# Moving the skewed loads of a relative-position attention from SyncE's queue to ScalarE's

## The chip, the cores and the metric

The kernel runs on all 8 cores of one Trainium2 chip. A core has TensorE (PE in the profile; PEld is its loading of weights), VectorE (DVE), ScalarE (ACT), GpSimd (POOL) and SyncE (SP), which work on queues of their own and meet at semaphores. Matrix products land in PSUM banks of 128 x 512 words, the rest of the data stands in SBUF, and 16 DMA engines a core move data between SBUF and HBM. A DMA is issued by an instruction on the queue of SyncE or ScalarE; the queue goes on while the data move, and a semaphore tells when they have landed. The metric is the device time of the slowest core in microseconds (us).

## The reference

A batch of 64 sequences of 256 frames with 128 channels goes through a convolution over 5 frames, a batch norm over all sequences, ReLU, an attention with relative positions, and a last normalised stage. What bears on this case is the attention:

```python
q_u = (q + pos_bias_u).transpose(0, 2, 1, 3)
q_v = (q + pos_bias_v).transpose(0, 2, 1, 3)
matrix_bd = jnp.matmul(q_v, p.transpose(0, 1, 3, 2))
matrix_bd = rel_shift(matrix_bd)[:, :, :, :T] * scale
scores = jnp.matmul(q_u, k.transpose(0, 1, 3, 2)) * scale + matrix_bd
attn = jax.nn.softmax(scores.astype(jnp.float32), axis=-1).astype(x.dtype)
out = jnp.matmul(attn, v)
```

with 8 heads of 16 channels, T = 252 frames, and `rel_shift` moving row t of the position scores by t places, so that each query meets the positions relative to itself. Each core computes the attention of its own 8 sequences.

## The kernel before

The kernel has three blocks in turn. `stats_block` forms the moments of the batch norm from all 64 sequences, `project_block` makes queries and keys, and `attend_block`, which the change touches, does the rest, from 162 us of the profiled execution on.

`attend_block` works in **steps**: N = 64, each a pair of sequences for one head and one half of the 256 query frames. Four steps (HALF_STEPS) make a **half**, of which there are 16 (HALVES). The skew of `rel_shift` is made by memory: TensorE multiplies queries and positions in **groups** of 16 frames (`raw`, line 1131, 8 groups a half, 128 in all) into a PSUM bank; ScalarE or VectorE copies the group to `raw_sb` (`copy_raw`, lines 1266 and 1332); four groups make a **chunk** c, 2 chunks a half, 32 in all, which SyncE stores in one DMA to `scratch_scores` in HBM (`store_raw`, line 1045). `load_bd` (line 1057) reads the scores of half h back with a row pitch that is one element short, which skews them, into one of 4 buffers `bd`, as two DMAs of half the sequences each.

In a step n TensorE computes the content scores into `s_p` (line 1165) and, two by two, the groups 24 + 2n and 25 + 2n of a later half; in some steps it also places a tile of keys (line 1149). VectorE adds `bd` and finds the maximum (`add_positions`, line 1348), ScalarE takes two exponentials (`exps`, line 1280), VectorE inverts the sums, GpSimd scales (line 1111), TensorE transposes the weights (line 1194) and, two steps on, multiplies them with the values (line 1212).

The order of ScalarE in a step is written out: the copies of the step's two groups, the copy of a key tile if there is one, then `exps(n)`. The groups share three PSUM banks (`raw_p`), so that TensorE can write a group only when the one three places before has been copied. Groups 0 to 23 are computed ahead of step 0, with keys, queries and values between them (the list `early`). So chunk c is copied at the latest in step 2c - 11, half h in step 4h - 9, and half h is used from step 4h on.

The order of SyncE is written out too: it stores the chunks in turn; behind the first chunk of half h it issues both loads of half h - 1, each after waiting until both chunks of that half have landed; behind the second chunk it sometimes reloads query stacks (`load_queries`, three DMAs on line 122). While SyncE waits, nothing behind it is issued. `raw_sb` has 6 slots; the copies of chunk c wait for the landing of chunk c - 6.

Of the kernel before, what the change touches and what calls it, by code (L numbers as in the profile page):

```python
# [23 lines left out]
QUERIES, KEYS, RAW = 0, 1, 2  # L24
# [4 lines left out]
def wait(engine, semaphore, value):  # L29

    if value > 0:
        engine.wait_ge(semaphore, value)


def dram(ap, offset, pattern):
    return bass.AP(tensor=ap.tensor, offset=offset, ap=pattern)
# [829 lines left out]
def attend_block(nc, s, movers, ident, eps, wv_sb, bv_rows, wo_sb, bo_rows, xn_t, parts, v_sb, p_stack, q_stack, k_stack, q_loaded,  # L866
# [4 lines left out]
    HALVES = 2 * s.H  # L871
    HALF = s.GROUPS // 2
    HALF_STEPS = s.B // 2
    FIRST = 2 * HALF + 2 * s.CHUNK
    CHUNKS = HALF // s.CHUNK
# [17 lines left out]
    with ExitStack() as ctx:  # L893
# [63 lines left out]
        def half_of(m):  # L957
            pair, rest = divmod(m, 4)
            return 2 * pair + rest % 2, rest // 2
# [78 lines left out]
        @block.sync  # L1038
        def _(sp):
            def store_raw(c):  # L1040
                wait_copied(sp, s.CHUNK * (c + 1))
                half, i = divmod(c, CHUNKS)
                head, a = half_of(half)
                i += CHUNKS * a
                sp.dma_start(dram(scratch, head * scratch.shape[1] + s.CHUNK * i * s.group_step(),
                                  [[s.PITCH, s.WROWS], [s.group_step(), s.CHUNK], [1, s.STORED]]),
                             raw_sb[:, c % RAW_SLOTS, :, :]).then_inc(raw_stored[c % RAW_SLOTS], 16)

            def load_bd(half, part):
                head, a = half_of(half)  # L1050
                for c in range(CHUNKS * half, CHUNKS * (half + 1)):
                    sp.wait_ge(raw_stored[c % RAW_SLOTS], 16 * (c // RAW_SLOTS + 1))

                wait(sp, s_summed, 2 * HALF_STEPS * (half - 3))
                query = s.B * s.PITCH - 1
                first, end = s.B // 2 * part, s.B // 2 * (part + 1)
                sp.dma_start(bd[:, half % BUFFERS, first:end, :],
                             dram(scratch, head * scratch.shape[1] + s.TT * a * query + s.WIN - 1 + first * s.PITCH,
                                  [[query, s.TT], [s.PITCH, s.B // 2], [1, s.T]]))\
                  .then_inc(bd_loaded[half % BUFFERS][part], 16)  # L1060

            def load_queries(head):
                wait(sp, raw_ready, 2 * s.GROUPS * (head // 2 - Q_SLOTS + 1))
                wait(sp, q_turned, s.PAIRS * (head // 2 - Q_SLOTS + 1))
                load_stack(sp, s, q_stack, parts, QUERIES, QUERY_SLOTS, head, q_loaded)


            for c in range(CHUNKS * HALVES):
                store_raw(c)
                half, late = divmod(c, CHUNKS)  # L1070
                if half >= 1 and late == 0:
                    load_bd(half - 1, 0)
                    load_bd(half - 1, 1)
                elif half >= 1:
                    pair, rest = divmod(half, 4)
                    if pair and rest in (1, 2) and 2 * pair + rest + 1 < s.H:
                        load_queries(2 * pair + rest + 1)
            load_bd(HALVES - 1, 0)
            load_bd(HALVES - 1, 1)
            for f, done, count in ((0, out_by_dve, 4), (1, out_by_act, 4), (LAST, out_by_dve, 8)):  # L1080
                sp.wait_ge(done, count)
                store_output(sp, f)
            sp.wait_ge(out_stored, 16 * 2 * (len(OUT_ROWS[0]) + len(OUT_ROWS[1])))
# [176 lines left out]
        def _(act):  # L1260
            def copy_raw(q):
                c = q // s.CHUNK
                act.wait_ge(raw_ready, q + 1)
                if c >= RAW_SLOTS:
                    act.wait_ge(raw_stored[c % RAW_SLOTS], 16 * (c // RAW_SLOTS))
                nc.scalar.activation(raw_sb[:, c % RAW_SLOTS, q % s.CHUNK, :], bank((RAW, q))[0:s.WROWS, 0:s.STORED], ACT.Copy)\  # L1266
                  .then_inc(raw_by_act, 1)

            def copy_keys(k):
                pair, x = divmod(k, 4)  # L1270
                act.wait_ge(keys_ready, k + 1)
                wait(act, s_ready, 2 * s.B * (pair - K_SLOTS + 1))
                nc.scalar.activation(k_stack[:, pair % K_SLOTS, 2 * x:2 * x + 2, :].rearrange("p b t -> p (b t)"),
                                     bank((KEYS, k))[:, :], ACT.Copy).then_inc(keys_copied, 1)
# [9 lines left out]
            for kind, number in early:  # L1284
                if kind == KEYS:
                    copy_keys(number)
                if kind == RAW and number % 3 != 1:
                    copy_raw(number)
            for n in range(N):

                for q in raw_groups(n):
                    copy_raw(q)
                if key_tile(n) is not None:
                    copy_keys(key_tile(n))
                if n - 3 >= DVE_COPIES:
                    copy_weights(nc.scalar.copy, act, n - 3, e_copied_by_act)
                exps(n)
            def deviation(f):
                tiles = slice(4 * f, 4 * (f + 1))
                act.wait_ge(moments_done, f + 1)  # L1300
                nc.scalar.activation(std[:, tiles], mv[:, tiles, 1], ACT.Sqrt, bias=eps[0:s.TT, 0:1]).then_inc(std_done, 1)
# [178 lines left out]
```

## Time and profile before

| | |
|---|---|
| median of 3 runs | 340.27 us (339.77 to 340.31) |
| the profiled execution | 340.35 us |
| its span on the slowest core | 338.6 us (cores: 334.9 to 338.6 us) |
| TensorE busy | 304.6 us (90%) |
| VectorE busy | 224.6 us (66%) |
| ScalarE busy | 171.5 us (51%) |
| GpSimd busy | 151.4 us (45%) |
| DMA moved | 50.16 MB, 148 GB/s on average over the span |

The page gives each engine's busy time, the span in 40 slices, and the chain of waits that ended last; the trace gives the instructions of any stretch with what ended the idle time before them. Issues of DMAs stand on the queues SPq and ACTq and don't count as busy. PEclk is the share of TensorE's full clock that was granted.

### The profile page before, as it was taken

What the parts mean: (1) busy time and instruction counts of PE and PEld (TensorE: products, weight loads), DVE (VectorE), ACT (ScalarE), POOL (GpSimd) and SP (SyncE); (2) the same over time, 40 slices, a digit from 0 to 9 for tenths busy, and PEclk for the clock granted to TensorE, in tenths of its full rate; (3) what the DMA queues carried; (4) which work ended last, traced back from release to release, by engine and by line L of the source; (5) the groups of instructions that cost most, each with busy time, mean ns of one, the idle gap of its engine ahead of it and who ended that gap; (6) DMA issues with size and microseconds to landing.
All of it is one profiled execution on the core that took longest, in us unless ns stands there. A gap on an engine that the chain in (4) does not pass through costs nothing.

```text
span 338.6 us, 5728 instructions; the slowest of 8 cores (334.9 to 338.6 us)
## 1 busy us (share of the span) xinstructions
PE 304.6 (90%) x1803; PEld 232.6 (69%) x1803; DVE 224.6 (66%) x595; ACT 171.5 (51%) x482; POOL 151.4 (45%) x138
## 2 busy tenths in 40 slices
PE   1699999999999999378888999998999999999980
PEld 1587788788888888343765777776777776766770
DVE  0496998493976002397574688777888888875655
ACT  3215470403030002369449778887788877544562
POOL 1458405494990000340643675449443954444310
PEclk9999999999999999759796799999999999999996
DMA  7955023504010000001586877997999888974013
GB/s 179 236 156 179 0 70 126 194 24 171 16 54 27 3 0 2 2 1 43 182 251 168 261 217 236 292 292 238 256 292 300 261 255 255 245 201 122 1 39 85
DMA packets 43659, 50.16 MB, mean 148 GB/s; under 512 B 3767, under 2 KB 42006, under 8 KB 42702
## 3 DMA queue, kind: packets, MB, share of 16 engines
q1 hardware_dynamic: 43106, 49.55, 49.2%
q10 hardware_dynamic: 524, 0.25, 0.3%
q8 instruction: 15, 0.25, 0.3%
q14 instruction: 14, 0.11, 0.1%
HBM read 27.76 MB, written 18.86 MB: 138 GB/s over the span
## 4 chain that ended last, share of the span: by engine, by line
PE 34%; DMA 10%; DVE 4%; issue 1%; ACT 1%; SPq 0%; DVEq 0%; ACTq 0%
PE o_p L1212 14%; PE e_p L1194 8%; DMA scratch_scores<-raw_sb 7%; PE s_p L1165 5%; DMA bd<-scratch_scores 3%; PE raw_p L1149 3%; PE o_p L1181 1%; PE raw_p L1231 1%; PE raw_p L1224 1%; PE raw_p L1131 1%; DVE q_stack L1408 1%; ACT e_sb L1280 1%; DVE y L1365 1%; DVE stats L1370 0%; DVE v_sb L1403 0%
## 5 line engine op out<-in xcount | busy, mean ns | idle before, releaser
L1111 POOL TENSOR_TENSOR e_sb<-e_sb,inverse 128x504 f32<-128x504 f32 x64 | 65.7, 1028 | 69.1 <-DVE inverse L1337 67.3
L388 PE MATMUL gram_p<-x_parts 128*128 128x512 f32 x336 | 83.2, 356 | 0.0
L1280 ACT ACTIVATE e_sb<-x_neg,neg_max 128x252 f32<-128x252 f32 x128 | 63.6, 500 | 27.5 <-DVE neg_max L1348 25.6
L1212 PE MATMUL o_p<-e_t,v_sb 128*32 128x128 f32 x512 | 68.3, 277 | 3.4 <-DVE y L1362 1.8
L388 PEld LDWEIGHTS gram_p<-x_parts 128*128 128x128 f32 x336 | 62.9, 188 | 10.9 <-issue 0.9
L1212 PEld LDWEIGHTS o_p<-e_t,v_sb 128*32 128x32 f32 x512 | 51.3, 110 | 14.7 <-issue 8.3
L317 POOL TENSOR_TENSOR x_raw<-x_raw,m_rows 128x3200 f32<-128x3200 f32 (+2 forms) x6 | 40.7, 6776 | 43.4 <-DMA x_raw<-in_x_rest 32.6
L1348 DVE CUSTOM_DVE_ANT_0 x_neg<-s_p,bd 128x252 f32<-128x252 f32 x128 | 48.2, 414 | 14.9 <-DMA bd<-scratch_scores 9.9
L391 PE MATMUL gram_p<-x_parts 128*128 128x512 f32 x112 | 44.3, 395 | 0.0
L997 DVE COPY e_t<-e_p 128x512 f32<-128x512 f32 x56 | 38.3, 685 | 7.5 <-PE o_p L1212 5.4
L1194 PE MATMUL e_p<-ident,e_sb 128*128 128x128 f32 x256 | 42.7, 291 | 0.0
L1266 ACT ACTIVATE raw_sb<-raw_p 128x272 f32<-128x272 f32 x110 | 37.1, 388 | 7.6 <-PE raw_p L1131 6.9
L565 DVE TENSOR_TENSOR x_parts<-x_raw,x_parts 128x3200 fp32r<-128x3200 f32 (+2 forms) x6 | 30.4, 5073 | 13.0 <-ACT x_parts L493 13.0
L1194 PEld LDWEIGHTS e_p<-ident,e_sb 128*128 128x128 f32 x256 | 28.8, 144 | 10.1 <-issue 3.1
L1165 PE MATMUL s_p<-k_stack,q_rows 64*128 64x256 f32 x128 | 32.9, 337 | 1.2 <-DVE raw_sb L1332 1.2
L493 ACT ACTIVATE x_parts<-x_raw 128x3200 fp32r<-128x3200 f32 (+2 forms) x6 | 15.8, 2627 | 35.8 <-PE gram_p L391 27.8
L1131 PE MATMUL raw_p<-p_stack,q_stack 64*128 64x272 f32 x114 | 30.9, 349 | 3.0 <-PEq L678 2.0
L1165 PEld LDWEIGHTS s_p<-k_stack,q_rows 64*128 64x128 f32 x128 | 19.4, 189 | 15.5 <-issue 8.8
L558 DVE TENSOR_REDUCE sums<-x_raw 128x128 f32<-128x2688 f32 (+2 forms) x6 | 26.8, 4464 | 0.0
L1096 POOL CAST q_rows<-q_stack 128x512 fp32r<-128x512 f32 x16 | 18.1, 1139 | 14.4 <-DMA q_stack<-parts 11.5
L1280 ACT ACTIVATION_READ_ACCUMULATOR e_sb<-x_neg,neg_max 128x1 f32 x128 | 24.3, 190 | 0.0
L391 PEld LDWEIGHTS gram_p<-x_parts 128*128 128x128 f32 x112 | 21.0, 187 | 4.7
(185 smaller groups left out, 356.2 us busy)
## 6 DMA issues: line engine op xcount, KB each, us to landing
scratch_scores<-raw_sb SPq DMA_DIRECT2D x32, 544.0 KB, 7.6
bd<-scratch_scores SPq DMA_DIRECT2D x32, 504.0 KB, 5.7
x_raw<-in_x_rest SPq DMA_DIRECT2D x4, 1600.0 KB, 8.0
q_stack<-parts SPq DMA_DIRECT2D x18, 128.0 KB, 6.2
x_raw<-in_x_rest SPq DMA_DIRECT2D x1, 1536.0 KB, 10.7
x_in<-in_x_own SPq DMA_DIRECT2D x2, 512.0 KB, 7.8
x_raw<-in_x_rest SPq DMA_DIRECT2D x1, 768.0 KB, 7.8
p_stack<-pos_parts SPq DMA_DIRECT2D x24, 32.0 KB, 1.8
```

The costliest lines, as they stand in the source:

```text
L317: nc.gpsimd.tensor_tensor(data, data, m_rows[:, :].unsqueeze(1).to_broadcast([PARTS, SIZES[i] + HALO, s.D]), ALU.subtract).then_inc(centre ...
L388: nc.tensor.matmul(gram_p[bank][:, 0:2 * lags * s.D], high, data[:, t + lag:t + lag + lags, :, :].rearrange("p t a c -> p (t a c)"), start ...
L391: last = nc.tensor.matmul(gram_p[3][:, :], low, data[:, t + 1:t + s.CONTEXT, HIGH, :], start=first, stop=end)
L997: op(e_t[:, n % 2, :], e_p[n % 2][:, :]).then_inc(done, 1)
L1111: nc.gpsimd.tensor_tensor(data, data, inverse[:, n % E_SLOTS, :].unsqueeze(2).to_broadcast([s.TT, 2, s.T]), ALU.mult).then_inc(normed, 1)
L1131: nc.tensor.matmul(bank((RAW, q))[0:s.WROWS, 0:s.STORED], queries, p_stack[rows, pair, window:window + s.STORED], start=True, stop=True)\
L1165: last = nc.tensor.matmul(s_p[n % 2][0:s.TT, s.TP * i:s.TP * (i + 1)], q_rows[rows, pair % Q_ROWS, b, s.TT * a:s.TT * (a + 1)], k_stack[ro ...
L1194: last = nc.tensor.matmul(e_p[n % 2][:, c:c + s.TT], e_sb[:, n % E_SLOTS, i, PARTS * j:PARTS * (j + 1)], ident[0:s.TT, 0:s.TT], start=True ...
L1212: last = nc.tensor.matmul(o_p[rows, place:place + s.TT], v_sb[:, b, j, head // 2, cols], e_t[:, n % 2, c:c + s.TT], start=(j == 0), stop=( ...
L1266: nc.scalar.activation(raw_sb[:, c % RAW_SLOTS, q % s.CHUNK, :], bank((RAW, q))[0:s.WROWS, 0:s.STORED], ACT.Copy)\
L1280: nc.scalar.activation(e_sb[:, n % E_SLOTS, a, 0:s.T], x_neg[:, n % 2, a, :], ACT.Exp, scale=-1.0, bias=neg_max[:, n % 2, a:a + 1], accum_ ...
L1348: nc.vector.tensor_tensor_reduce(x_neg[:, n % 2, i, :], s_p[n % 2][0:s.TT, s.TP * i:s.TP * i + s.T], bd[:, half % BUFFERS, b, :], scale=-1 ...
```

## The change

The two loads of a half leave SyncE's queue. ScalarE issues both, one behind the other, after the same waits. Their places are fixed: half 0 behind the copy of group 15 among the early work, half 1 behind the exponentials of step 0, and half h (2 to 15) behind the exponentials of step 4h - 6. SyncE keeps the stores and the query stacks, in the old order, and no longer waits for scores to land.

```diff
--- before.py
+++ after.py
@@ -1046,19 +1046,6 @@
                                   [[s.PITCH, s.WROWS], [s.group_step(), s.CHUNK], [1, s.STORED]]),
                              raw_sb[:, c % RAW_SLOTS, :, :]).then_inc(raw_stored[c % RAW_SLOTS], 16)
 
-            def load_bd(half, part):
-                head, a = half_of(half)
-                for c in range(CHUNKS * half, CHUNKS * (half + 1)):
-                    sp.wait_ge(raw_stored[c % RAW_SLOTS], 16 * (c // RAW_SLOTS + 1))
-
-                wait(sp, s_summed, 2 * HALF_STEPS * (half - 3))
-                query = s.B * s.PITCH - 1
-                first, end = s.B // 2 * part, s.B // 2 * (part + 1)
-                sp.dma_start(bd[:, half % BUFFERS, first:end, :],
-                             dram(scratch, head * scratch.shape[1] + s.TT * a * query + s.WIN - 1 + first * s.PITCH,
-                                  [[query, s.TT], [s.PITCH, s.B // 2], [1, s.T]]))\
-                  .then_inc(bd_loaded[half % BUFFERS][part], 16)
-
             def load_queries(head):
                 wait(sp, raw_ready, 2 * s.GROUPS * (head // 2 - Q_SLOTS + 1))
                 wait(sp, q_turned, s.PAIRS * (head // 2 - Q_SLOTS + 1))
@@ -1068,15 +1055,10 @@
             for c in range(CHUNKS * HALVES):
                 store_raw(c)
                 half, late = divmod(c, CHUNKS)
-                if half >= 1 and late == 0:
-                    load_bd(half - 1, 0)
-                    load_bd(half - 1, 1)
-                elif half >= 1:
+                if late:
                     pair, rest = divmod(half, 4)
                     if pair and rest in (1, 2) and 2 * pair + rest + 1 < s.H:
                         load_queries(2 * pair + rest + 1)
-            load_bd(HALVES - 1, 0)
-            load_bd(HALVES - 1, 1)
             for f, done, count in ((0, out_by_dve, 4), (1, out_by_act, 4), (LAST, out_by_dve, 8)):
                 sp.wait_ge(done, count)
                 store_output(sp, f)
@@ -1266,6 +1248,20 @@
                 nc.scalar.activation(raw_sb[:, c % RAW_SLOTS, q % s.CHUNK, :], bank((RAW, q))[0:s.WROWS, 0:s.STORED], ACT.Copy)\
                   .then_inc(raw_by_act, 1)
 
+            def load_bd(half):
+                head, a = half_of(half)
+                for c in range(CHUNKS * half, CHUNKS * (half + 1)):
+                    act.wait_ge(raw_stored[c % RAW_SLOTS], 16 * (c // RAW_SLOTS + 1))
+
+                wait(act, s_summed, 2 * HALF_STEPS * (half - 3))
+                query = s.B * s.PITCH - 1
+                for part in range(2):
+                    first, end = s.B // 2 * part, s.B // 2 * (part + 1)
+                    act.dma_start(bd[:, half % BUFFERS, first:end, :],
+                                 dram(scratch, head * scratch.shape[1] + s.TT * a * query + s.WIN - 1 + first * s.PITCH,
+                                      [[query, s.TT], [s.PITCH, s.B // 2], [1, s.T]]))\
+                      .then_inc(bd_loaded[half % BUFFERS][part], 16)
+
             def copy_keys(k):
                 pair, x = divmod(k, 4)
                 act.wait_ge(keys_ready, k + 1)
@@ -1286,6 +1282,8 @@
                     copy_keys(number)
                 if kind == RAW and number % 3 != 1:
                     copy_raw(number)
+                if (kind, number) == (RAW, 2 * HALF - 1):
+                    load_bd(0)
             for n in range(N):
 
                 for q in raw_groups(n):
@@ -1295,6 +1293,10 @@
                 if n - 3 >= DVE_COPIES:
                     copy_weights(nc.scalar.copy, act, n - 3, e_copied_by_act)
                 exps(n)
+                if n == 0:
+                    load_bd(1)
+                if n % HALF_STEPS == 2 and n // HALF_STEPS + 2 < HALVES:
+                    load_bd(n // HALF_STEPS + 2)
             def deviation(f):
                 tiles = slice(4 * f, 4 * (f + 1))
                 act.wait_ge(moments_done, f + 1)
```

## Rows read from the trace of the kernel before

**Rows 1.** Page, part 1: busy us (share of the span) x instructions, by engine

```profile
PE 304.6 (90%) x1803; PEld 232.6 (69%) x1803; DVE 224.6 (66%) x595; ACT 171.5 (51%) x482; POOL 151.4 (45%) x138
```

**Rows 2.** Spans and granted clocks of the cores

```profile
core 1: 338.6 us, clock 0.952
...
core 7: 337.5 us, clock 0.952
```

**Rows 3.** Windows, core 7: PE PEld DVE ACT POOL busy, clock, DMA share, GB/s

```profile
182.00:184.00 2.00, 1.14 (x4) 0.80 (x4) 0.96 (x7) 2.00 (x10) 1.03 (x1) 0.50 0.67 150
190.00:192.00 2.00, 2.00 (x11) 1.40 (x12) 0.03 (x1) 1.09 (x4) 1.02 (x1) 0.50 0.57 87
206.00:306.00 100.00, 100.00 (x750) 73.58 (x749) 81.73 (x303) 78.58 (x275) 56.23 (x55) 1.00 0.89 260
```

**Rows 4.** Windows, core 1, the same stretch

```profile
206.00:306.00 100.00, 97.48 (x728) 71.51 (x728) 80.63 (x296) 75.03 (x265) 54.71 (x54) 1.00 0.87 254
```

**Rows 5.** Waits of VectorE, core 1 (total us, times, longest)

```profile
DVE x_neg L1348 <- DMA bd<-scratch_scores: 9.9, 9, 1.7
```

**Rows 6.** Chain of waits, core 1 (start us, us, what)

```profile
270.89 7.08 DMA scratch_scores<-raw_sb
...
279.03 7.86 DMA scratch_scores<-raw_sb
286.93 4.89 DMA bd<-scratch_scores
```

**Rows 7.** SyncE's queue, core 7, first steps (start us, us, operation)

```profile
170.44 1.60 SPq L1057 DMA_DIRECT2D bd<-scratch_scores  x2
172.72 3.58 SPq L1045 DMA_DIRECT2D scratch_scores<-raw_sb  x2
181.14 0.91 SPq L1057 DMA_DIRECT2D bd<-scratch_scores  x2
182.15 1.39 SPq L1045 DMA_DIRECT2D scratch_scores<-raw_sb  x2
```

**Rows 8.** SyncE's queue, core 1, the longest pair of loads

```profile
286.93 2.42 SPq L1057 DMA_DIRECT2D bd<-scratch_scores  x2
```

**Rows 9.** Timeline, core 7, one steady step

```profile
210.95 0.28 PE L1131 MATMUL raw_p<-p_stack,q_stack 64*128 64x272 f32 x1
211.15 0.69 ACT L1266 ACTIVATE raw_sb<-raw_p 128x272 f32<-128x272 f32 x2
...
212.53 0.50 ACT L1280 ACTIVATE e_sb<-x_neg,neg_max 128x252 f32<-128x252 f32 x1 [0.70 <-DVE neg_max L1348]
...
212.97 0.28 PE L1131 MATMUL raw_p<-p_stack,q_stack 64*128 64x272 f32 x1
```

**Rows 10.** Timeline of ScalarE, core 7, first steps

```profile
172.26 0.43 ACT L1266 ACTIVATE raw_sb<-e_p 128x272 f32<-128x272 f32 x1
174.33 0.40 ACT L1266 ACTIVATE raw_sb<-raw_p 128x272 f32<-128x272 f32 x1 [1.64 <-PE raw_p L1131]
...
178.85 0.69 ACT L1266 ACTIVATE raw_sb<-raw_p 128x272 f32<-128x272 f32 x2 [0.97 <-PE raw_p L1131]
...
180.40 0.68 ACT L1266 ACTIVATE raw_sb<-raw_p 128x272 f32<-128x272 f32 x2
...
183.93 0.71 ACT L1266 ACTIVATE raw_sb<-raw_p 128x272 f32<-128x272 f32 x2
```

**Rows 11.** Timeline of TensorE, core 7, first steps

```profile
182.87 0.59 PE L1131 MATMUL raw_p<-p_stack,q_stack 64*128 64x272 f32 x1 [0.86 <-ACT raw_sb L1266]
...
185.40 0.59 PE L1131 MATMUL raw_p<-p_stack,q_stack 64*128 64x272 f32 x1
```

**Rows 12.** Timeline of VectorE, core 7, the last copy of chunk 5

```profile
177.89 0.43 DVE L1332 COPY raw_sb<-raw_p 128x272 f32<-128x272 f32 x1
```

**Rows 13.** Page, part 6: issues, KB each, median us to landing

```profile
scratch_scores<-raw_sb SPq DMA_DIRECT2D x32, 544.0 KB, 7.6
bd<-scratch_scores SPq DMA_DIRECT2D x32, 504.0 KB, 5.7
```

## The prediction

> **What bounds the kernel now.** I first read the page's engine lines: TensorE (PE) is busy for 90% of the span and ScalarE (ACT) for 51% [rows 1], so work moved to ScalarE looks free. But an average hides the stages. Next the list of cores: the time is that of the slowest, core 1 with 338.6 us; core 7 is close behind with 337.5 [rows 2]. Outside the span lie 340.35 (the profiled execution) less 338.6, 1.75 us. The profiled execution is 0.08 us over the median of the runs, 340.27, so nothing has to be scaled.
>
> The two cores differ in one thing. From 206 to 306 us TensorE of core 7 is busy for all of 100 us [rows 3], that of core 1 for 97.48 [rows 4]: 2.5 us lost. VectorE of core 1 waits nine times for a skewed load, 9.9 us in all [rows 5]. The chain of waits shows how [rows 6]: a store takes 7.08 us from issue to landing; at its landing SyncE issues the next load and behind it the next store, which takes 7.86 us; the load behind that lands 4.89 us later and releases VectorE. SyncE takes stores and loads in one order, so the store of a half's second chunk goes out only when the one before has landed and the load that waited for it is issued. This loop runs at the pace of TensorE: it just fits on core 7 and just doesn't on core 1.
>
> **The change, part by part.** 32 load issues leave SyncE for ScalarE, as 16 pairs: half 0 after the copy of group 15, half 1 after the exponentials of step 0, half h from 2 on after those of step 4h-6.
>
> *SyncE.* Stores go out as soon as their copies are done, and the loop is gone. On core 1 at most its 2.5 us come back; on core 7 nothing can, as TensorE is never idle there [rows 3]. The bound is then 337.5 us: a gain of 1.1 us at the slowest core, not of 2.5.
>
> *ScalarE, steady stage.* An undisturbed pair of issues takes SyncE 0.91 us (181.14 in [rows 7]), the dearest 2.42 us [rows 8]. No row shows one on ScalarE; I take 0.91, as SyncE's last pair is mostly alone as ScalarE's would be, and keep 0.7 and 2.4 as ends. What hides it: a copy that starts at 211.15 frees its bank near 211.5, and TensorE writes that bank again at 212.97 [rows 9]. ScalarE can be 1.5 us late before TensorE notices, and it waited 0.70 us for VectorE in the same step, so it catches up before the next load, four steps of 2.02 us (210.95 to 212.97) later. Cost: 0. At 2.4 us an issue, 0.9 us would show in each half. Ahead of the issue ScalarE waits for the store of chunk 2h+1, whose copies ended three steps and the rest of one before: 3 x 2.02 + 1.7 = 7.8 us (1.7 from the end of the copies, 211.84, to that of two exponentials from 212.53). A store needs 7.1 to 7.9 us behind a load in the same queue [rows 6]; beside the load, in a queue of its own, I expect 6 us. Margin 1.8 us. Queued behind this wait is all that ScalarE does: the copies that free TensorE's banks, then the exponentials.
>
> *ScalarE, first steps.* Here the change costs, on all cores alike. Load 0 comes at 172.7 us on core 7, after the copy at 172.26, where ScalarE stood idle for 1.64 us [rows 10]; on SyncE the pair began at 170.44 and took 1.60 us [rows 7]. So it is hidden, but it lands 2.2 us later, close to step 0; I add 0.3 us for that (0 to 1). From 178.85 on ScalarE has no gap up to the copies at 183.93 [rows 10], and TensorE waits 0.86 us for its copies before 182.87 [rows 11]. Load 1 falls in there, ahead of the copies at 180.40: 0.91 us, all of it late. Its own wait, for the store at 172.72 [rows 7], should be met, as that store is no longer behind load 0. Load 2 falls ahead of the copies at 183.93, now at 184.84, and waits for chunk 5, whose last copy starts at 177.89 and takes 0.43 us [rows 12]. Before, its store went out behind load 1, at 182.15 [rows 7]; now it can go at 178.35. Ahead of it since 172.7 us lie load 0 (2 x 504 KB) and two stores; with its own 544 KB that is 2.7 MB [rows 13]. At 254 to 260 GB/s, the means from 206 to 306 us [rows 3, 4], that takes 10.4 to 10.6 us, with some 1.5 us of latency up to 184.8; load 1 shares the engines from 182 us on and adds up to 1.5 us more. I take 1.1 us of waiting (0 to 4), then 0.91 of issue. ScalarE is then 0.91 + 1.1 + 0.91 = 2.9 us late at the copies of step 3. TensorE reuses the first of those banks at 185.40 [rows 11], 1.1 us after its copy, and is itself 0.9 us late from load 1. So it loses 0.9 us to load 1 and 2.9 - 0.9 - 1.1 = 0.9 us to load 2: 1.8 us.
>
> *The clock gives half of that back.* TensorE's granted clock on core 7 is 0.50 in the windows at 182 and 190 us, the level of 1.2 GHz, and 1.00 from 206 us on, 2.4 GHz [rows 3]. Work missed in the slow stretch is made up at twice the rate after it, if the clock comes back at the same moment: 1.8 us lost there are 0.9 us at the end. Should the added idle time hold the clock down for two such windows longer (4 us), that costs 2 us on top.
>
> **The sum** for core 7: 337.5 + 0.9 + 0.15 (half of load 0's 0.3) = 338.55 us, and with the 1.75 around it 340.3. Core 1 would be at 338.6 - 2.5 + 1.05 = 337.15, no longer the slowest. Waits err to the long side, so I say **340.4 us**: what the cured loop gives, the first steps take.
>
> **Weighed against the Trainium skill.** A store behind a load lands after 7.08 to 7.86 us [rows 6]. The Trainium skill, "DMA: Bandwidth & Descriptors", section "Issuing engines are not separate DMA queues", says that transfers of several issuing engines interleave on the same 16 DMA engines, and that a second issuer saves issue time alone; by that rule stores and loads together get no faster, only their order changes, and the sum would stay 340.4, as it asks no bandwidth. An issue pair lasts 0.91 to 2.42 us on SyncE [rows 7, 8]. The Trainium skill, "Perfetto Trace Analysis", section "DMA Instruction — HWDGE", says that two sequencers share the block that generates descriptors, and that a profiled issue includes waiting for it; by that rule ScalarE's issues would stretch beside SyncE's, which is the second rival.
>
> **Rivals.**
> - *Slower: ScalarE waits longer for the store of chunk 5, or the slow clock lasts longer.* For it: ScalarE and TensorE are both without slack there [rows 10, 11], and the wait is bounded only by 4 us. At 4 us TensorE loses 4.7 us, 2.35 at the end: 337.5 + 2.35 + 0.15 + 1.75 = 341.75. With the clock back 4 us late instead it is 340.3 + 2 = 342.3, with both about 344. I give it 342. It decides from a wait of some 2 us. Against it: the DMA engines ran at 0.67 and 0.57 in the windows at 182 and 190 us [rows 3], so there is room. Chance 0.31.
> - *Slower: a new loop.* ScalarE closes one of its own: store landed, load issued, next copies (0.69 us), next store (0.46). With a landing of 7.1 to 7.9 us and 0.91 of issue it takes 9.2 to 10.0 us, where TensorE needs 4 x 2.02 = 8.1 and somewhat more where keys are placed. It decides if a store beside a load lands no sooner than behind one, or if issues take 2.4 us. At 0.3 us a half over 14 halves it gives 340.4 + 4.2 = 344.6 us. Against it: the 1.5 us of slack, and core 7's full 100 us with the same transfers. Chance 0.10.
> - *Faster: the first steps absorb the loads.* If store 5 has landed when ScalarE asks, load 2's 0.91 us is within the slack of 1.1, and load 1 alone costs 0.9, 0.45 at the end: 337.5 + 0.45 + 1.75 = 339.7; a slow clock that ends 2 us sooner brings it to 338.7. I give it 339.3. Chance 0.17.
> - That the change doesn't do what it says isn't open: the loads are issued where the diff has them.
>
> **How the numbers follow.** Forecast (first steps and cured loop in balance, 339.6 to 341.0 us): 0.42. The range goes from 339.0 to 344.6 us; above it lie the longest waits together, below it a luckier clock. What a measurement can tell from no change is 0.2%, 0.7 us: 339.6 to 340.95. Faster than that 0.17, same 0.42, slower 0.31 + 0.10 = 0.41.
>
> **What would show it.** Right: no wait of VectorE for a skewed load after 206 us; TensorE full from 206 to 306 us on core 1 too; on ScalarE a gap of about 0.9 us after the exponentials of step 0 and of about 2 us after those of step 2, ended by a store; a smaller spread of the cores. Wrong: ScalarE waiting for stores after 206 us (the new loop); issue pairs on ScalarE well over 0.91 us; the granted clock at 0.5 past 192 us; no gap at step 2.

## The result, and the profile after

The changed kernel takes 343.98 us in the median, against 340.19 for the kernel before beside it: a ratio of 1.0117, with a 95% interval of 1.0082 to 1.0153. That is 3.8 us slower (2.8 to 5.2). One of the changed kernel's four runs, of 361.3 us, fell in a slow state, in which four of the eight cores show a lower granted clock; it counts in this median, while the ratio and the interval are taken without such runs. The profiled execution took 344.72 us, with a span of 342.9. Beside three other kernels later the same comparison gave 1.0107 (1.0061 to 1.0153).

First the page, its parts 1, 3 and 6 (part 3: queue, packets, MB, share of 16 engines; part 6 as in [rows 13]):

```profile
PE 305.8 (89%) x1803; PEld 233.9 (68%) x1803; DVE 220.3 (64%) x595; ACT 171.2 (50%) x482; POOL 148.7 (43%) x138
...
q1 hardware_dynamic: 26210, 33.03, 30.7%
q10 hardware_dynamic: 17420, 16.77, 18.4%
...
scratch_scores<-raw_sb SPq DMA_DIRECT2D x32, 544.0 KB, 6.1
bd<-scratch_scores ACTq DMA_DIRECT2D x32, 504.0 KB, 6.0
```

The loads are on the other queue now, and the median store lands 6.1 us after its issue, where it took 7.6 [rows 13]. The change did what it says. Busy times are within 2% of those of before [rows 1], TensorE's 1.2 us above; so what was added is mostly idle time. The cores, as in [rows 2]:

```profile
core 1: 334.8 us, clock 0.963
...
core 3: 340.3 us, clock 0.950
core 4: 342.9 us, clock 0.952
```

Core 1, the slowest before, is 3.8 us shorter in this profile, and core 4 took its place. Over all runs this is no story of one core: the mean of the eight spans rose from 335.8 (28 runs of before) to 338.7 us (6 runs of after beside them), the slowest of the eight from 338.6 to 342.1, and in other executions other cores are last.

When was it lost? The windows of core 4, columns as in [rows 3]:

```profile
176.00:186.00 10.00, 5.61 (x24) 3.70 (x24) 4.12 (x21) 6.04 (x22) 2.76 (x3) 0.71 1.01 264
186.00:196.00 10.00, 10.00 (x61) 7.20 (x61) 6.55 (x25) 8.24 (x28) 5.61 (x7) 0.78 0.95 320
196.00:206.00 10.00, 8.85 (x70) 6.38 (x68) 8.31 (x31) 6.41 (x25) 7.16 (x7) 1.00 0.76 216
206.00:226.00 20.00, 17.56 (x119) 12.77 (x120) 11.70 (x42) 13.68 (x50) 7.20 (x7) 0.91 0.90 256
226.00:246.00 20.00, 20.00 (x156) 14.91 (x155) 16.21 (x62) 16.97 (x58) 13.32 (x13) 1.00 0.84 250
```

Three holes in TensorE's time, at the start, between 196 and 206 us and between 206 and 226 us, and then it is full. On the eight cores together: from 176 to 206 us TensorE is busy for 26.28, 26.44, 27.74, 24.47, 24.46, 25.67, 26.18 and 25.92 us, 25.9 in the mean, against 28.0 in the profile of before, made in the same way. From 206 to 306 us the means are the same, 99.3 and 99.3: cores 1 and 3 of before lost 2.5 and 3.0 us there, cores 4 and 6 of after lose 2.6 and 1.4, for another reason. The waits of core 4 name it (total us, times, longest):

```profile
ACT raw_sb L1248 <- PE raw_p L1113: 14.2, 14, 2.9
...
ACT raw_sb L1248 <- issue: 9.9, 5, 4.1
...
DVE x_neg L1350 <- PE s_p L1147: 8.3, 7, 3.4
...
PE raw_p L1113 <- ACT raw_sb L1248: 7.2, 5, 2.8
```

The row of [rows 5], VectorE waiting for a skewed load, is gone; no core waits for a load after 206 us. In its place ScalarE's copies (L1248) start late, by "issue" and by TensorE, TensorE waits for these copies, and VectorE for TensorE. The timeline of ScalarE shows what stands ahead of such a copy. Load 1, after step 0:

```profile
178.67 0.20 ACT L1276 ACTIVATION_READ_ACCUMULATOR e_sb<-x_neg,neg_max 128x1 f32 x1
180.31 0.93 ACTq L1260 DMA_DIRECT2D bd<-scratch_scores  x2
181.34 0.69 ACT L1248 ACTIVATE raw_sb<-raw_p 128x272 f32<-128x272 f32 x2 [2.47 <-issue]
...
185.56 0.69 ACT L1248 ACTIVATE raw_sb<-raw_p 128x272 f32<-128x272 f32 x2 [0.54 <-issue]
```

The exponentials end at 178.87, then nothing happens until the load is issued at 180.31; the copies are 2.47 us late. The row at 185.56 follows load 2: its gap is only 0.54. Loads 4 and 5, in what should be the steady stage:

```profile
202.51 0.19 ACT L1276 ACTIVATION_READ_ACCUMULATOR e_sb<-x_neg,neg_max 128x1 f32 x1
204.57 0.93 ACTq L1260 DMA_DIRECT2D bd<-scratch_scores  x2
205.60 0.69 ACT L1248 ACTIVATE raw_sb<-raw_p 128x272 f32<-128x272 f32 x2 [2.89 <-PE raw_p L1113]
...
214.66 1.70 ACTq L1260 DMA_DIRECT2D bd<-scratch_scores  x2
216.46 0.69 ACT L1248 ACTIVATE raw_sb<-raw_p 128x272 f32<-128x272 f32 x2 [4.08 <-issue]
```

The releaser "PE raw_p" in the row at 205.60 is the kind that had long been done: TensorE had filled that bank before 205 us, and what ended the idle time is the store. The trace gives each store by itself (start, then time to landing); these are the stores of chunks 3, 9 and 11 on core 4, which loads 1, 4 and 5 wait for:

```profile
L1045 SPq DMA_DIRECT2D scratch_scores<-raw_sb x1: 359/359/359, 171.1 to 171.1; - x1
...
DMA to landing us min/median/max: 9.2/9.2/9.2
...
L1045 SPq DMA_DIRECT2D scratch_scores<-raw_sb x1: 360/360/360, 195.8 to 195.8; - x1
...
DMA to landing us min/median/max: 8.7/8.7/8.7
...
L1045 SPq DMA_DIRECT2D scratch_scores<-raw_sb x1: 359/359/359, 206.3 to 206.3; - x1
...
DMA to landing us min/median/max: 8.3/8.3/8.3
```

171.1 + 9.2 = 180.3, 195.8 + 8.7 = 204.5, 206.3 + 8.3 = 214.6: each load is issued within 0.1 us of that landing. From one load to the next lie 10.5, 10.1 and 9.8 us (194.1, 204.6, 214.7, 224.5), later 7.9 to 9.1 but for one of 9.8. That is a loop: load issued, copies of the next half's last steps, store, landing, load. All eight cores show it: the gap ahead of ScalarE's next copy is 1.8 us at load 1 in the mean of the cores, 1.5 at load 3, 2.2 at load 4, 1.8 at load 5, 1.2 at load 6, and at load 9 0.1 to 1.5. Of loads 3 to 15, 70 of the 104 on the eight cores are issued within 0.1 us of the landing that they wait for.

Not all of such a gap is waiting. At load 1 of core 4 the store lands at 180.23, the pair is issued from 180.31 to 181.24, and the copy starts at 181.34: 1.1 of the 2.47 us come behind the landing. At load 5, whose pair took 1.70 us, it is 1.9 of 4.08. The exponentials are over by then, so nothing hides the issue.

The last hole costs twice. TensorE has nothing to do from 214.5 on, and then its clock drops (first a row of its timeline, then windows):

```profile
216.91 0.39 PE L1113 MATMUL raw_p<-p_stack,q_stack 64*128 64x272 f32 x1 [2.39 <-ACT raw_sb L1248]
```

```profile
214.00:216.00 2.00, 0.52 (x4) 0.29 (x3) 1.50 (x8) 0.00 (x0) 1.03 (x1) 1.00 0.99 265
216.00:218.00 2.00, 1.09 (x6) 0.77 (x7) 0.00 (x0) 1.54 (x6) 0.00 (x0) 0.94 0.92 268
218.00:220.00 2.00, 2.00 (x10) 1.40 (x11) 0.38 (x2) 1.66 (x8) 1.03 (x1) 0.50 0.83 195
220.00:222.00 2.00, 2.00 (x12) 1.39 (x11) 1.82 (x7) 1.17 (x3) 0.10 (x1) 0.71 1.08 384
```

Worked out from these windows, the clock takes 2 x (0.06 + 0.50 + 0.29) = 1.7 us, on top of the 2.39. Core 4 alone shows this: the granted clock of the other seven is 1.00 in the mean from 206 to 240 us.

### The profile page after: what moved, and what is told of

It is laid out like the page before. It is cut to its first block, busy times and chain, and to the rows that moved or that the text cites. A ratio compares the mean times of both kernels' runs of the same rounds, so it can differ in the third digit from the quotient of the medians.

```text
span 342.9 us, 5712 instructions; the slowest of 8 cores (334.8 to 342.9 us)
## 1 busy us (share of the span) xinstructions
PE 305.8 (89%) x1803; PEld 233.9 (68%) x1803; DVE 220.3 (64%) x595; ACT 171.2 (50%) x482; POOL 148.7 (43%) x138
## 4 chain that ended last, share of the span: by engine, by line
PE 34%; DMA 8%; ACT 3%; DVE 3%; issue 3%; ACTq 2%; DVEq 0%
PE o_p L1194 14%; DMA scratch_scores<-raw_sb 8%; PE e_p L1176 8%; PE s_p L1147 5%; PE raw_p L1131 3%; ACTq L1260 2%; ACT e_sb L1276 1%; ACT raw_sb L1248 1%; PE raw_p L1213 1%; PE raw_p L1206 1%; PE o_p L1163 1%; PE raw_p L1113 1%; DVE x_neg L1350 1%; DVE stats L1372 0%; ACT k_stack L1269 0%
## 5 line engine op out<-in xcount | busy, mean ns | idle before, releaser
L317 POOL TENSOR_TENSOR x_raw<-x_raw,m_rows 128x3200 f32<-128x3200 f32 (+2 forms) x6 | 38.9, 6490 | 50.0 <-DMA x_raw<-in_x_rest 39.4
L1248 ACT ACTIVATE raw_sb<-raw_p 128x272 f32<-128x272 f32 x110 | 37.5, 392 | 24.7 <-PE raw_p L1113 14.2
L1113 PE MATMUL raw_p<-p_stack,q_stack 64*128 64x272 f32 x114 | 31.6, 355 | 9.4 <-ACT raw_sb L1248 7.2
L565 DVE TENSOR_TENSOR x_parts<-x_raw,x_parts 128x3200 fp32r<-128x3200 f32 (+2 forms) x6 | 29.7, 4942 | 14.6 <-ACT x_parts L493 14.6
L1113 PEld LDWEIGHTS raw_p<-p_stack,q_stack 64*128 64x128 f32 x114 | 18.1, 194 | 12.6 <-ACT raw_sb L1248 8.3
```

The source lines that it names most:

```text
L317: nc.gpsimd.tensor_tensor(data, data, m_rows[:, :].unsqueeze(1).to_broadcast([PARTS, SIZES[i] + HALO, s.D]), ALU.subtract).then_inc(centre ...
L1113: nc.tensor.matmul(bank((RAW, q))[0:s.WROWS, 0:s.STORED], queries, p_stack[rows, pair, window:window + s.STORED], start=True, stop=True)\
```

## The experiments

The theory after this reading: **ScalarE now stands wherever a store has not landed, and its wait sits in the path that fills the next store.** The rivals are the issues themselves, the first steps alone, and the second queue (loads beside stores slow the stores down). All ratios are against the kernel before on the same chip, with 95% intervals. 1% is 3.4 us.

### Issues without waits

The kernel before, with the change's sixteen pairs of DMA issues on ScalarE, but tiny ones (4 KB) that wait for nothing; the real loads stay on SyncE (the calls, at the change's sixteen places, are left out here):

```diff
+            def issue_pair(half):
+                for part in range(2):
+                    act.dma_start(dummy[:, 2 * half + part, :], ident[:, 0:8]).then_inc(dummy_moved, 16)
...
```

> The kernel before, with 16 pairs of DMAs of 4 KB each (SBUF to SBUF, their data used by nothing) issued by ScalarE without any wait at the places of the change; the real loads stay on SyncE. It prices the issue alone. If the issue costs, as my forecast has it in the first steps, TensorE loses about 1 to 1.8 us at half clock: 0.5 to 1 us, so 340.7 to 341.2 us. If the wait is all of it: 340.0 to 340.4. If the issue is the whole loss: 343 to 344.

340.14 us, ratio 1.0002 (0.9972 to 1.0032). Its trace shows why, here core 4:

```profile
208.89 0.49 ACT L1286 ACTIVATE e_sb<-x_neg,neg_max 128x252 f32<-128x252 f32 x1
209.17 0.67 ACTq L1273 DMA_DIRECT2D issue_target<-ident  x1
...
209.95 0.69 ACT L1268 ACTIVATE raw_sb<-raw_p 128x272 f32<-128x272 f32 x2 [0.47 <-PE raw_p L1133]
```

The issue at 209.17 runs while the exponential at 208.89 is still busy; a pair of 0.49 and 0.67 us leaves a gap of 0.47. The real pairs of the change do the same where their wait is met (core 4 of after, load 9):

```profile
250.43 0.37 ACTq L1260 DMA_DIRECT2D bd<-scratch_scores  x1
...
250.82 0.53 ACTq L1260 DMA_DIRECT2D bd<-scratch_scores  x1
251.16 0.19 ACT L1276 ACTIVATION_READ_ACCUMULATOR e_sb<-x_neg,neg_max 128x1 f32 x1
251.45 0.40 ACT L1248 ACTIVATE raw_sb<-raw_p 128x272 f32<-128x272 f32 x1
```

0.92 us of issue, 0.1 us of gap. So issues whose wait is met are out: by the interval they cost at most 1.1 us of the 3.8. This run doesn't price an issue behind a wait that is not met. There the issue comes after the exponentials, with nothing to hide it, and its 1 us or more is part of the gaps of every kernel below that waits and loads on ScalarE.

### One step later, in three parts

All loads from half 1 on one step later on ScalarE:

```diff
-                if n == 0:
+                if n == 1:
                     load_bd(1)
-                if n % HALF_STEPS == 2 and n // HALF_STEPS + 2 < HALVES:
+                if n % HALF_STEPS == 3 and n // HALF_STEPS + 2 < HALVES:
```

> The changed kernel with every load from half 1 on issued one step later on ScalarE: behind the exponentials of steps 1 and 4h-5 in place of 0 and 4h-6. If the loss (343.98 against 340.19 us) comes from ScalarE waiting for a store to land (gaps of 2.47, 2.89 and 4.08 us before the copies on the slowest core), a step of 2.0 us more takes nearly all of the wait away, the loads still land (6 to 9 us) before step 4h, and the time falls to 338.5 to 340.5 us. If the loss is the 0.93 us of issue in ScalarE's order, the time stays at 343 to 344.5. If it is two queues moving data at once, it stays too.

341.49 us, ratio 1.0051 (1.0022 to 1.0081), above the 338.5 to 340.5 expected. ScalarE's gaps from load 3 on shrink to 0.4 to 1.5 us, without a wait for a store, and some 0.6 of the 1.1% is back. The rest is not: on seven of eight cores the late loads of the first steps now keep VectorE waiting once, for 0.9 to 3.8 us; on core 0

```profile
DVE x_neg L1350 <- DMA bd<-scratch_scores: 3.7, 1, 3.7
```

Then the two parts apart. Loads 3 to 15 one step later, the first three as the change has them:

```diff
-                if n % HALF_STEPS == 2 and n // HALF_STEPS + 2 < HALVES:
+                if n % HALF_STEPS == (2 if n < HALF_STEPS else 3) and n // HALF_STEPS + 2 < HALVES:
```

> The changed kernel with the loads of halves 3 to 15 one step later on ScalarE, those of halves 0 to 2 where the change puts them. Wait theory: the waits of 1 to 4 us ahead of loads 3 to 6 go, that of load 1 (1 to 2.5 us of ScalarE in the first steps) stays; 341.0 to 342.5 us. If the first steps were all that costs, it stays at 343.5 to 344.5.

341.93 us, ratio 1.0054 (1.0025 to 1.0083). And loads 1 and 2 one step later, the others as the change has them:

```diff
-                if n == 0:
+                if n == 1:
                     load_bd(1)
-                if n % HALF_STEPS == 2 and n // HALF_STEPS + 2 < HALVES:
+                if n % HALF_STEPS == (3 if n < HALF_STEPS else 2) and n // HALF_STEPS + 2 < HALVES:
```

> The changed kernel with the loads of halves 1 and 2 one step later, those of halves 3 to 15 where the change puts them. Wait theory: only the wait ahead of load 1 goes, the four of the loop of stores and waits stay; 342.0 to 343.5 us. If the first steps were all that costs, 340 to 341.5, as with all loads one step later (341.5).

343.13 us, ratio 1.0072 (1.0037 to 1.0106). Beside these, the changed kernel itself once more:

> The changed kernel itself, unaltered, beside the three others on the same chip, as their measure: 343 to 345 us, with ScalarE waits of 1 to 4 us ahead of loads 1 and 3 to 6 on most cores, each ended by the landing of the store that its load waits for.

343.91 us, ratio 1.0107 (1.0061 to 1.0153). So the steady waits are worth about half a per cent, and something in the first steps, which a step's delay doesn't wholly cure, about as much; the intervals of these four ratios overlap, so the split is rough.

### Loads 0 to 2 on SyncE in their old places, the others on ScalarE

```diff
+                if 1 <= half <= 3 and not late:
+                    load_bd(half - 1, 0)
+                    load_bd(half - 1, 1)
...
```

(with the two calls for halves 0 and 1 taken off ScalarE, and its loads starting with half 3, in the change's places)

> The changed kernel with the loads of halves 0, 1 and 2 back on SyncE in their old places, halves 3 to 15 on ScalarE. It parts the first steps from the rest. If the first steps are the cost (2.47 us gap before the copies of step 1), 339 to 341 us. If the waits before loads 3 to 6 are (2.89 and 4.08 us on the slowest core, 2 to 3 on most), it stays at 342 to 344.

345.35 us, ratio 1.0143 (1.011 to 1.0176): not below the change itself (1.0117, the intervals overlap), and above the 342 to 344 expected. A theory that the first three loads on ScalarE are all of the cost can't give that. Core 4, SyncE's queue and then ScalarE:

```profile
190.31 0.91 SPq L1057 DMA_DIRECT2D bd<-scratch_scores  x2
191.32 10.29 SPq L1045 DMA_DIRECT2D scratch_scores<-raw_sb  x3
```

```profile
199.49 0.95 ACTq L1276 DMA_DIRECT2D bd<-scratch_scores  x2
200.54 0.69 ACT L1264 ACTIVATE raw_sb<-raw_p 128x272 f32<-128x272 f32 x2 [7.89 <-issue]
```

Store 7 stands on SyncE behind load 2, goes out at 191.3 and lands 8.1 us later, at 199.4; ScalarE waits for it, 7.89 us in one piece, and TensorE idles for 5.78 us of them. The kernel before has this store as late, on core 4 from 190.74 to 197.97 us, and there TensorE works on, as only SyncE waits for it:

```profile
194.00:206.00 12.00, 12.00 (x97) 8.90 (x95) 9.75 (x39) 10.19 (x36) 8.69 (x9) 1.00 0.93 284
```

That speaks for the wait, whatever makes a store late.

### Waits alone

Loads on SyncE, but behind the store of a half's second chunk instead of ahead of the first:

```diff
-                if half >= 1 and late == 0:
+                if half >= 1 and late:
                     load_bd(half - 1, 0)
                     load_bd(half - 1, 1)
-                elif half >= 1:
```

> The kernel before, with the loads still on SyncE but behind the store of the second chunk of the next half, not of the first: ScalarE issues nothing. The store that a load waits for has then been out for one half when SyncE comes to it. If SyncE's serial loop was what cost core 1 its 2.5 us, and ScalarE's part is what costs the changed kernel, this gets the gain without the cost: 338.0 to 339.5 us. If the load is needed earlier than that (issued about step 4h-5, landing 6 to 9 us later), VectorE waits for loads and it is 340 to 343. If the traffic of stores beside loads is the cause, it is as the kernel before.

339.88 us, ratio 0.9977 (0.994 to 1.0013): level with before, a little above the 338.0 to 339.5 us expected. This kernel, with the change's sixteen waits on ScalarE and no issue:

```diff
+            def wait_for_stores(half):
+                for c in range(CHUNKS * half, CHUNKS * (half + 1)):
+                    act.wait_ge(raw_stored[c % RAW_SLOTS], 16 * (c // RAW_SLOTS + 1))
...
```

> The loads stay on SyncE, behind the second chunk's store, as in the run with SyncE behind the second store (339.9 us); ScalarE only waits, at the change's sixteen places, for the two stores that the change's load would wait for, and issues nothing. Wait theory (ScalarE stands where a store has not landed, copies of the next chunk come late, its store too): nearly the whole loss of the change returns without any load on its queue, 342.5 to 344.5 us, and ScalarE's copies (L1265 or near) show 1 to 4 us of idle time at loads 1 and 3 to 6. Theory of two queues (stores slow down because loads run beside them on another queue): 339 to 340.5 us, since all transfers are on one queue here.

341.95 us, ratio 1.005 (1.0016 to 1.0084). Waits alone cost, but less than the 342.5 to 344.5 us expected: seven of eight cores have one wait in the first steps, of 0.2 to 3.0 us, and none waits in the steady steps for over 1.2 us. On core 3, the slowest, ahead of the place of load 2, for store 5 (issued at 180.4, 8.8 us to landing):

```profile
189.23 0.69 ACT L1265 ACTIVATE raw_sb<-raw_p 128x272 f32<-128x272 f32 x2 [2.99 <-issue]
```

The same waits in the kernel before, with the loads in their old places ahead of the stores:

> The kernel before with its loads on SyncE in their old places (each pair ahead of the next chunk's store), and on ScalarE the change's sixteen waits for stores, without an issue. The stores of this order take 7.2 to 7.9 us from issue to landing at nearly every chunk, against 4.3 to 6.6 for the odd chunks of the run with waits alone behind the second store (342.0 us). Theory of waits times landings (a wait costs where the landing of the store is slow, from whatever reason): ScalarE now waits 1 to 4 us ahead of many loads, and the time is 343 to 346 us. Theory of the second queue (what costs is that ScalarE's own loads run beside SyncE's stores): 340 to 342 us, as all transfers are on one queue.

346.36 us, ratio 1.0171 (1.0121 to 1.0221), where 343 to 346 us was expected: at least as much as the change costs, with every load and store on one queue. A second queue isn't needed for a loss. But most of it lies in one place: TensorE is busy from 176 to 206 us for 23.7 us in the mean of the cores (28.0 before), with one long wait on each, 2.9 to 6.5 us ahead of the place of load 2, as store 5 is held on SyncE behind load 1; on core 0

```profile
189.70 0.69 ACT L1266 ACTIVATE raw_sb<-raw_p 128x272 f32<-128x272 f32 x2 [6.46 <-issue]
```

In the steady steps most waits are short: six cores have one of over 1 us ahead of a copy, or none, and core 1 has five of 1.1 to 1.3 us. Core 0 has seven of 1.1 to 2.7 us; here the profile names the store itself:

```profile
ACT raw_sb L1266 <- DMA scratch_scores<-raw_sb: 14.5, 12, 2.7
```

Four of them end at 208.4, 217.9, 227.0 and 235.8 us, 8.8 to 9.6 apart: on this core the loop runs for a while, and with no load on ScalarE's queue. So waits cost without a second queue; that the loop sets in on every core, as in the change, this run doesn't show. What differs between these two kernels with waits alone is how soon the awaited stores are issued and land. Mean over the eight cores of the profiled executions, us from the issue of a store to its landing, for the store that load 1 waits for (chunk 3) and those of loads 4 and 5 (chunks 9 and 11):

```
                                        chunk 3   chunk 9   chunk 11
before                                     7.3       7.3        7.6
waits behind the old order                 8.3       7.3        6.6
the change                                 8.6       7.9        6.6
the change, loads 1, 2 a step later        8.0       8.1        6.6
the change, loads 3.. a step later         8.1       5.1        4.0
all from load 1 a step later               8.4       5.6        4.8
SyncE behind second store                  5.0       6.4        5.5
the same and waits                         4.5       5.6        4.3
```

At these chunks a store that finds a pair of loads issued just ahead of it takes some 1 to 4 us longer, on either queue. By how much depends on the stage too: behind a pair, chunk 11 lands after 6.6 us in the change and after 7.6 in the kernel before. The change's places put a pair right ahead of the very store that the next pair waits for: load 3 at 194.1, store 9 at 195.8 on core 4, and load 4 waits for store 9.

### The first three and the others, apart

Loads 0 to 2 on ScalarE as in the change, the others on SyncE behind the second store (SyncE's part of the edit is left out here):

```diff
-                if n % HALF_STEPS == 2 and n // HALF_STEPS + 2 < HALVES:
-                    load_bd(n // HALF_STEPS + 2)
+                if n == 2:
+                    load_bd(2)
```

> Loads of halves 0 to 2 on ScalarE in the change's places, those of halves 3 to 15 on SyncE behind the second chunk's store: the first steps of the change alone. Theory of waits: the wait ahead of load 1 and the slow store of chunk 3 beside load 0 stay, the loop from load 3 on is gone; 341 to 342.5 us. If the change's loss lay in the steady steps alone: 339.5 to 340.5.

342.57 us, ratio 1.0055 (1.0023 to 1.0087). Loads 0 to 2 on SyncE behind the second store, the others on ScalarE in the change's places (n % HALF_STEPS == 2 and n > 2):

> Loads of halves 0 to 2 on SyncE behind the second chunk's store, loads of halves 3 to 15 on ScalarE in the change's own places: the steady part of the change alone, one step earlier than the run that came out level with before (340.7 against 340.7). Theory of waits: the store that load 3 to 6 wait for runs beside the load ahead of it and lands late, so ScalarE's waits of 1 to 4 us come back, 341.5 to 343.5 us; with the first steps alone (ratio 1.0055) this makes up the change's 1.011. If the loop needs the disturbed start of the first three loads, it does not set in: 340 to 341.

343.69 us, ratio 1.0084 (1.0049 to 1.0118). The loop sets in by itself, without the change's first three loads on ScalarE; on core 7, the slowest:

```profile
214.34 1.95 ACTq L1276 DMA_DIRECT2D bd<-scratch_scores  x2
216.40 0.69 ACT L1264 ACTIVATE raw_sb<-raw_p 128x272 f32<-128x272 f32 x2 [3.79 <-issue]
```

And the same with loads 3 to 15 one step later (the edit against the change, without SyncE's part):

```diff
-                if n == 0:
-                    load_bd(1)
-                if n % HALF_STEPS == 2 and n // HALF_STEPS + 2 < HALVES:
+                if n % HALF_STEPS == 3 and n > 3 and n // HALF_STEPS + 2 < HALVES:
```

> Loads of halves 0 to 2 on SyncE behind the second chunk's store, loads of halves 3 to 15 on ScalarE one step later than the change has them. Theory of waits: nothing on ScalarE waits for a store, so the loads on its queue cost nothing, 339.5 to 341 us. Theory that a load on ScalarE's queue beside SyncE's stores costs by itself: 341 to 342.5, as with all loads one step later (341.4).

340.66 us, ratio 0.9989 (0.9956 to 1.0021): level with before, with thirteen of sixteen pairs on ScalarE. On core 0, the slowest, ScalarE's copies start late behind "issue" seven times, for 0.6 us at most, and the store of chunk 9 lands after 3.5 us (5.2 in the mean of the cores):

```profile
ACT raw_sb L1264 <- issue: 3.2, 7, 0.6
```

```profile
L1045 SPq DMA_DIRECT2D scratch_scores<-raw_sb x1: 359/359/359, 197.2 to 197.2; - x1
...
DMA to landing us min/median/max: 3.5/3.5/3.5
```

It differs from the kernel ahead of it in one step alone, and on no core is a load from half 3 on issued within 1 us of the landing that it waits for.

The account: the first three loads on ScalarE 0.55%, 1.9 us (0.8 to 3.0); the other places 0.84%, 2.9 us (1.7 to 4.0); both, the change, 3.6 to 4.0 us. The parts sum to 4.8, within what the intervals allow. What is shown is that the places of ScalarE's waits make the loss and that issues without waits don't; how much of each gap is the waiting and how much the issue behind it, no run parts. No kernel of the study beats the one before by more than the measurement is uncertain.

## Why the prediction was right and wrong

340.4 us was forecast as the likeliest, "what the cured loop gives, the first steps take"; 343.98 came. The range, 339.0 to 344.6, holds it, and the sign had 0.41 on its side, as much as no change. But the case that came true is the rival with the lowest chance, the new loop, at 0.10 and 344.6 us, together with first steps dearer than forecast. That the range holds the result is partly luck: its upper end is the price of that rival, and that price came from too small a loss in too many halves. By its steps:

**SyncE: right on the mechanism, the gain not seen.** VectorE's waits for loads are gone, 9.9 us on core 1 [rows 5] and 11.1 on core 3 before, and core 1 is shorter. But the 1.1 us that this was to bring at the slowest core can't be found: the kernel that cures the loop on SyncE's own queue is at 0.9977 (0.994 to 1.0013), the one that cures it from ScalarE at 0.9989 (0.9956 to 1.0021). Which core is slowest changes from run to run, so the excess of core 1 in one profile was no price of the whole.

**The issues: the size right, the cost half right.** 0.91 us forecast for a pair, 0.92 to 0.93 in most rows, up to 2.1. In the first steps the forecast made all of load 1's pair late, 0.9 us; with the wait met it runs under exponentials that ScalarE has already started, and sixteen such pairs came to 1.0002. In the steady stage it put the pair at 0; behind a wait that was not met, 1.1 to 1.9 us lay between the landing and the next copy (core 4, loads 1, 4 and 5).

**The wait in the steady stage: the step that failed.** "beside the load, in a queue of its own, I expect 6 us. Margin 1.8 us." From load 7 on the landing is near that (core 4's odd stores from chunk 15 on: 5.5 to 6.4 us in eight of nine cases), but the margin is not: 40 of the 72 loads on the eight cores are still issued within 0.1 us of it, and none more than 1.4 us behind it. And at chunks 7, 9 and 11 the landing took 7.7, 8.7 and 8.3 us on core 4, longer than all of the time that the forecast had for it, 7.8 us, at two of the three; TensorE then had to wait. The row that said so was [rows 6], 7.08 and 7.86 us for a store behind a load; I set it aside because the queue would be another one. At chunk 9 the runs show no part of the queue in this: behind or beside a load just issued, a store takes 7.3 to 8.3 us, and 5.1 to 6.4 where the pair comes after it. Why the change's landings get shorter after chunk 9, no run shows. The rival had about the right landing (7.1 to 7.9) and the right loop, but too long a life for it: 0.3 us in each of fourteen halves, where the traces have 1.2 to 2.2 us of gap at four loads and little from load 7 on.

**The first steps: right that they cost, wrong in which load.** Forecast: load 1 without a wait, load 2 with 1.1 us, 1.05 us at the end. Measured: 1.9 us (0.8 to 3.0). Load 1's wait was not met: store 3 went out 0.75 us behind load 0 (171.07 and 170.32 on core 4) and took 9.2 us. Of that wait the forecast said that it "should be met, as that store is no longer behind load 0", which is the same error as above; it was still behind it, on the other queue. Load 2, forecast to cost most, cost less: on every core it was issued 0.08 us behind the landing of store 5, but mostly under exponentials that still ran, so that the gap was 0.54 us on core 4 and 0.8 in the mean, about its issue. Store 5 went out early, at 176.76 us on core 4 (182.15 on core 7 before [rows 7]). That part the change does deliver: the run with waits behind the old order shows what it would cost otherwise, 6.46 us at this place.

**The clock: half of it.** That time lost in the slow stretch counts half was taken as given, and no run here isolates it. What was missing is the other direction: a late hole can bring the low clock back, 1.7 us on core 4.

**"What would show it".** "ScalarE waiting for stores after 206 us" was named as the sign of the new loop, and it is there, on core 4 at 214.66. Of the signs of being right, no core's VectorE waits for a load after 206 us, and TensorE of core 1 is full (99.99 of 100 us). The gap at step 0 is 1.8 us where 0.9 was forecast, that at step 2 0.8 where 2 was; and the cores lie further apart, 8.1 us against 3.7.

**Transfers side by side.** At chunk 9 a store next to a load took 7.3 us with every transfer on one queue, and 7.9 with the loads on a second. The Trainium skill, "DMA: Bandwidth & Descriptors", section "Issuing engines are not separate DMA queues", says that DMAs of several issuers run interleaved on the same 16 engines and that a second issuer saves issue time alone. These two numbers agree with it; the forecast cited it for bandwidth but then priced the wait as if the second queue were separate. From chunk 13 on the odd stores land after 6.4 us in the change and 7.4 before, in the mean of the cores. There the store goes out some 1.3 us or more behind the pair's second issue in the change and mostly 0.5 before, and no run parts this distance from the queue.

In the profile of the changed kernel 21 of the 256 load issues took 0.75 to 1.74 us where the others mostly took 0.37 to 0.53, and none of the 21 had an issue of SyncE within 0.1 us of it. The Trainium skill, "Perfetto Trace Analysis", section "DMA Instruction — HWDGE", holds that the profiled issue includes waiting for a shared block; the forecast's case of issues that stretch beside SyncE's is not what these rows show, and what stretched them stays open.

## What to carry to other kernels

An issue moved to a busy engine brings the waits that guard it, and these are what costs: sixteen pairs of issues alone were worth 1.0002, the waits alone 1.005 and, with slower stores, 1.017. Behind a wait that is not met the issue adds its own time, as nothing is left to run over it. Before moving one, find the transfer that it waits for, measure how long that takes with the neighbours it will have (not with an empty queue), and place the issue so late that the longest landing is past; here one step later, with the first three left on SyncE, made thirteen pairs free within 0.4%. And check whether the wait closes a loop through the engine's own next work: then the lateness of one turn can come back at the next, as it did here at loads 3 to 6.

## What the runs showed of the hardware

- A store of 544 KB that was issued within some 2 us behind a pair of 504 KB loads landed after 7.3 to 8.3 us at chunk 9 in the mean of eight cores, and after 5.1 to 6.4 us where the pair came behind it, whichever engine issued the pair. At chunk 11 it was 6.1 to 7.6 us behind a pair and 4.0 to 5.5 ahead of one.
- A pair of DMA issues on ScalarE of 0.92 us left a gap of 0.1 us between its computing instructions when its wait was met and it followed exponentials: the rows of the issue overlap theirs. Where the wait was met only after them, 1.1 to 1.9 us lay between the landing and the next copy.
- Single issues of a load on ScalarE took up to 1.74 us with no issue of SyncE near them.
- After TensorE had stood idle for 2.39 us in the steady stage, its granted clock fell from 1.00 to 0.50, from 2.4 to 1.2 GHz, in the window at 218 us, and was back at 1.00 at 222; it stayed at 1.00 behind a hole of 1.2 us at 206 us.
- In the kernel before, the stores took 7.2 us or more, in the mean of the cores, at 24 of the 29 chunks from chunk 3 on, and only SyncE waited for them; the kernel with loads 3 to 15 a step later and the first three on SyncE has 5.5 us in the median over all cores against 7.3, and is not measurably faster.
